# One-hot tables for four node groups per VectorE instruction, stored in interleaved pairs

## The edit

`hot` now runs once for four groups: one tensor-tensor comparison makes the four `hot_key` tables (784 numbers a partition) and one the four `hot_lo` tables (512), where before each table was one tensor-scalar comparison. The four groups lie as two pairs, the two groups of a pair interleaved, so all operands of the comparison are float16 with an innermost run of two neighbouring numbers, and TensorE reads a single table with a step of two elements. The ring is two such sets of four. `count` waits once for four groups. The iota holds each position twice; a plain copy of it (`places`) serves `hot_chunk`. To make room, `ones` and two vectors move to memory of the first phase, with one more small load.

```diff
-HOTS = 4
+HB = 4
+IN = 2
+RING = 2
-        self.iota = mem.sb("iota", [P, KW], F16)
+        self.iota = mem.sb("iota", [P, KW, IN], F16)
-            nc.gpsimd.iota(sh.iota[:], pattern=[[1, KW]], base=0, channel_multiplier=0,
+            nc.gpsimd.iota(sh.iota[:], pattern=[[1, KW], [0, IN]], base=0, channel_multiplier=0,
...
+def ring(g):
+
+    return g // HB % RING
...
-        self.hot_key = sb("f_hot_key", [P, HOTS, KW], F16)
-        self.hot_lo = sb("f_hot_lo", [P, HOTS, P], F16)
+        self.hot_key = sb("f_hot_key", [P, RING, HB // IN, KW, IN], F16)
+        self.hot_lo = sb("f_hot_lo", [P, RING, HB // IN, P, IN], F16)
...
         def count(strip, g):
 
             n = strip.s * SG + g
+            r = ring(g)
             if g % 2 == 0:
                 wait(pe, self.a_built, strip.s * (SG // 2) + g // 2 - 1)
-            pe.wait_ge(self.hot_done, 2 * n + 2)
+            if g % HB == 0:
+                pe.wait_ge(self.hot_done, strip.s * (2 * SG // HB) + 2 * (g // HB) + 2)
             nc.tensor.matmul(self.ps_build[:, g // 2 % 2, (g % 2) * KW:(g % 2 + 1) * KW],
-                             self.hot_lo[:, g % HOTS, :], self.hot_key[:, g % HOTS, :],
+                             self.hot_lo[:, r, g % HB // IN, :, g % IN], self.hot_key[:, r, g % HB // IN, :, g % IN],
                              start=True, stop=True).then_inc(self.counted, 1)
...
         def hot(strip, g):
 
+            if g % HB:
+                return
             n = strip.s * SG + g
-            wait(dve, self.counted, n - HOTS + 1)
-            nc.vector.tensor_scalar(self.hot_key[:, g % HOTS, :], sh.iota[:, 0:KW], sh.key_t[:, bass.ds(n, 1)], None,
-                                    ALU.is_equal).then_inc(self.hot_done, 1)
-            nc.vector.tensor_scalar(self.hot_lo[:, g % HOTS, :], sh.iota[:, 0:P], sh.lo_t[:, bass.ds(n, 1)], None,
-                                    ALU.is_equal).then_inc(self.hot_done, 1)
+            r = ring(g)
+            wait(dve, self.counted, n - (RING - 1) * HB)
+            for hot_t, column, width in ((self.hot_key, sh.key_t, KW), (self.hot_lo, sh.lo_t, P)):
+                keys = column[:, bass.ds(n, HB)].rearrange("p (q g) -> p q g", g=IN)
+                nc.vector.tensor_tensor(hot_t[:, r],
+                                        sh.iota[:, 0:width, :].unsqueeze(1).to_broadcast([P, HB // IN, width, IN]),
+                                        keys.unsqueeze(2).to_broadcast([P, HB // IN, width, IN]),
+                                        ALU.is_equal).then_inc(self.hot_done, 1)
...
-            nc.vector.tensor_scalar(self.hot_dst[:, HOT_COL[j]:HOT_COL[j] + CHUNK_WIDTH[j]], sh.iota[:, 0:CHUNK_WIDTH[j]],
+            nc.vector.tensor_scalar(self.hot_dst[:, HOT_COL[j]:HOT_COL[j] + CHUNK_WIDTH[j]], self.places[:, 0:CHUNK_WIDTH[j]],
                                     sh.chunk_dst[:, bass.ds((strip.s - 1) * CH + j, 1)], None,
                                     ALU.is_equal).then_inc(self.dst_hot, 1)
```

More of the change, by code:

```diff
@@ L76, in __init__ @@
         self.ident16 = mem.sb("ident16", [P, P], F16)
-        self.ones = mem.sb("ones", [P, P])
         self.eps = mem.sb("eps", [P, 1])
-        self.iota = mem.sb("iota", [P, KW], F16)
-        self.vec = mem.sb("vec", [P, 6, D])
+        self.iota = mem.sb("iota", [P, KW, IN], F16)
+        self.vec = mem.sb("vec", [P, 4, D])
         self.key_t = mem.sb("key_t", [P, GW * GP], F16)
@@ L113, in __init__ @@
         sb, sem, ps = part.sb, part.sem, part.ps
+        shared.ones = sb("p_ones", [P, P])
         self.unscale = sb("p_unscale", [P, LAYERS])
@@ L116, in __init__ @@
         self.bound = sb("p_bound", [P, LAYERS])
+        self.affine = sb("p_affine", [P, 2, D])
         self.vec_abs = sb("p_vec_abs", [P, 6 * D])
@@ L191, in magnitudes @@
                                 0x7FFFFFFF, None, ALU.bitwise_and).then_inc(self.abs_done, 1)
-        self.link(dve, nc.vector.tensor_scalar(
-            self.vec_abs[:].bitcast(I32), vec[:].rearrange("p v d -> p (v d)").bitcast(I32), 0x7FFFFFFF, None,
-            ALU.bitwise_and))
+        for first, part in ((0, vec), (4 * D, self.affine)):
+            flat = part[:].rearrange("p v d -> p (v d)")
+            self.link(dve, nc.vector.tensor_scalar(
+                self.vec_abs[:, first:first + flat.shape[1]].bitcast(I32), flat.bitcast(I32), 0x7FFFFFFF, None,
+                ALU.bitwise_and))
         self.link(dve, nc.vector.tensor_reduce(self.vec_max[:], self.vec_abs[:].rearrange("p (v d) -> p v d", v=6),
@@ L230, in scales @@
         link(nc.vector.tensor_tensor(self.c_root[:], self.c_root[:], self.w_unscale[:], ALU.mult))
-        for row, factor in ((1, self.after[:, 1:2]), (2, self.after[:, 2:3]), (4, self.scale[:, 0:1]),
-                            (5, self.scale[:, 0:1])):
+        for row, factor in ((1, self.after[:, 1:2]), (2, self.after[:, 2:3])):
             link(nc.vector.tensor_scalar(vec[:, row, :], vec[:, row, :], factor, None, ALU.mult))
+        for row in range(2):
+            link(nc.vector.tensor_scalar(self.affine[:, row, :], self.affine[:, row, :], self.scale[:, 0:1], None,
+                                         ALU.mult))
     def split_weights(self, dve):
@@ L283, in pieces @@
     def pieces(self, dve, it):
-        nc, vec, xn = self.nc, self.sh.vec, self.x_norm[it % 2]
+        nc, affine, xn = self.nc, self.affine, self.x_norm[it % 2]
         hi, lo = (self.hp[:, 0, it * PT:(it + 1) * PT, part, :] for part in range(2))
@@ L288, in pieces @@
         dve.wait_ge(self.x_normed, it + 1)
-        self.link(dve, nc.vector.tensor_tensor(xn, xn, vec[:, 4:5, :].to_broadcast([P, PT, D]), ALU.mult))
-        self.link(dve, nc.vector.tensor_tensor(xn, xn, vec[:, 5:6, :].to_broadcast([P, PT, D]), ALU.add))
+        self.link(dve, nc.vector.tensor_tensor(xn, xn, affine[:, 0:1, :].to_broadcast([P, PT, D]), ALU.mult))
+        self.link(dve, nc.vector.tensor_tensor(xn, xn, affine[:, 1:2, :].to_broadcast([P, PT, D]), ALU.add))
         self.link(dve, nc.vector.tensor_scalar_max(hi, xn, 0.0))
@@ L368, in _ @@
             sp.dma_start(sh.vec[:].rearrange("p v d -> p (v d)"),
-                         vectors.rearrange("p v d -> p (v d)")).then_inc(params_in, 16)
+                         vectors[:, 0:4, :].rearrange("p v d -> p (v d)")).then_inc(params_in, 16)
+            sp.dma_start(feat.affine[:].rearrange("p v d -> p (v d)"),
+                         vectors[:, 4:6, :].rearrange("p v d -> p (v d)")).then_inc(params_in, 16)
             for it in range(BATCHES):
@@ L475, in _ @@
             nc.vector.tensor_copy(row_i[:], row_f[:]).then_inc(rows_ready, 1)
-            dve.wait_ge(params_in, 16)
+            dve.wait_ge(params_in, 32)
             feat.magnitudes(dve)
@@ L936, in __init__ @@
         self.idx = sb("f_idx", [P, 2, CH], I32)
+        self.places = sb("f_places", [P, P], F16)
         self.pace = sb("f_pace", [P, 2])
@@ L1323, in vector @@
                                          ALU.mult))
+        link(nc.vector.tensor_copy(self.places[:], sh.iota[:, 0:P, 0]))
         for g in range(SG):
```

## The computation

```python
def _sage_conv(x, src, dst, Wl, bl, Wr, num_nodes):
    msg = x[src]
    agg = jax.ops.segment_sum(msg, dst, num_segments=num_nodes)
    deg = jax.ops.segment_sum(jnp.ones((src.shape[0],), x.dtype), dst, num_segments=num_nodes)
    mean = agg / jnp.maximum(deg, 1.0)[:, None]
    return jnp.einsum('nd,od->no', mean, Wl) + bl + jnp.einsum('nd,od->no', x, Wr)

# kernel: two stages, all over the same src, dst
x = layernorm(x + sage_conv(relu(layernorm(x) * gamma + beta), W_l, b_l, W_r))          # layer 0
x = layernorm(x + conv3(relu(conv2(relu(conv1(x))))))                                    # layers 1 to 3
```

## The kernel as it stood

| what | value |
|---|---|
| time, median of 3 runs | 2317.51 us (2316.38 to 2319.93) |
| span of the profiled execution | 2313.4 us |
| mean granted TensorE clock over the span | 0.945 |
| busy: TensorE matmul, weight load | 89%, 78% |
| busy: VectorE, ScalarE, GpSimd | 54%, 24%, 55% |
| 200 to 250 us (first strip built alone, then the dense products begin): TensorE, VectorE busy | 47.45, 45.02 us |
| 700 to 940 us (last built strips of layer 0 and the last strip): TensorE, VectorE busy | 213.48, 162.32 us |
| 1400 to 2300 us (layers 2 and 3): TensorE, VectorE busy | 898.10, 343.68 us |

### One profiled run, no edit

How to read it: one execution, slowest core, us unless ns; L and a number is a source line. 1 busy time by engine, 2 the same in 40 slices (tenths; PEclk the granted TensorE clock), 3 DMA queues, 4 the chain that set the end, 5 groups by cost and what they waited for, 6 DMA issues and landing times. The chain is left out here.

```text
span 2313.4 us, 66193 instructions
## 1 busy us (share of the span) xinstructions
PE 2049.6 (89%) x22544; PEld 1804.4 (78%) x22544; DVE 1246.9 (54%) x5030; ACT 553.2 (24%) x1138; POOL 1280.4 (55%) x1579
## 2 busy tenths in 40 slices
PE   1006998898889897999999999999999999999998
PEld 1003887777778776999999998999999989999997
DVE  6886998798889873333333332333333334444444
ACT  4124554454445441111111111111111111111111
POOL 3303354454445432776666637766666377666663
PEclk8556999999999997999999999999999999999999
DMA  3514545455454465666666656666666566666664
GB/s 130 169 64 110 189 160 179 158 167 185 143 205 152 142 235 196 213 226 215 213 213 213 211 177 234 226 220 217 218 221 219 186 234 238 229 225 226 227 227 138
DMA packets 140907, 448.33 MB, mean 194 GB/s; under 512 B 34880, under 2 KB 91328, under 8 KB 131760
## 3 DMA queue, kind: packets, MB, share of 16 engines
q1 hardware_dynamic: 81088, 283.70, 32.0%
q0 software_dynamic: 59632, 162.22, 23.8%
HBM read 350.56 MB, written 95.25 MB: 193 GB/s over the span
## 5 line engine op out<-in xcount | busy, mean ns | idle before, releaser
L1180 POOL DMA_INDIRECT f_msg<-h_dram,f_idx x1216 | 1163.1, 956 | 336.6 <-issue 305.0
L1087 PE MATMUL f_ps_agg<-f_a,hp 128*128 128x256 f16 (+1 forms) x8232 | 1072.4, 273 | 7.1 <-issue 3.3
L1087 PEld LDWEIGHTS f_ps_agg<-f_a,hp 128*128 128x128 f16 x8232 | 742.8, 99 | 78.6 <-issue 7.6
L1087 PE MATMUL f_ps_build<-f_a,hp 128*128 128x256 f16 (+1 forms) x5096 | 602.6, 269 | 0.0
L1087 PEld LDWEIGHTS f_ps_build<-f_a,hp 128*128 128x128 f16 x5096 | 454.1, 98 | 43.5
L1237 DVE SCALAR_TENSOR_TENSOR f_y<-f_ps_proj,f_c_sum,vec 128x256 f32<-128x256 f32 x196 | 94.5, 482 | 512.8 <-PE f_ps_proj L1036 512.2
L1052 PE MATMUL f_ps_gather<-f_hot_dst,f_msg 128*128 128x64 f16 (+1 forms) x4864 | 350.6, 195 | 21.5 <-DMA f_msg<-h_dram,f_idx 11.6
L1118 ACT ACTIVATE f_a<-f_ps_build 128x392 f16<-128x392 f32 x544 | 270.6, 497 | 365.0 <-PE f_ps_build L1005 353.0
L1052 PEld LDWEIGHTS f_ps_gather<-f_hot_dst,f_msg 128*128 128x128 f16 x4864 | 299.8, 99 | 48.6 <-issue 16.1
L1208 DVE TENSOR_SCALAR f_hot_key<-iota,key_t 128x196 f16<-128x196 f16 x1088 | 300.6, 277 | 53.1 <-PE f_ps_build L1005 35.3
L1210 DVE TENSOR_SCALAR f_hot_lo<-iota,lo_t 128x128 f16<-128x128 f16 x1088 | 291.3, 268 | 1.2 <-issue 1.1
(11 more groups left out here) (127 smaller groups left out, 1011.9 us busy)
## 6 DMA issues: line engine op xcount, KB each, us to landing
f_a<-f_a_dram SPq DMA_DIRECT2D x51, 3136.0 KB
f_a_dram<-f_a SPq DMA_DIRECT2D x17, 3136.0 KB, 10.8
f_msg<-h_dram,f_idx POOLq DMA_INDIRECT x1216
h_dram<-hp SPq DMA_DIRECT2D x147, 128.0 KB
hp<-in_x_dram SPq DMA_DIRECT2D x7, 896.0 KB, 5.5
h_dram<-hp SPq DMA_DIRECT2D x7, 896.0 KB
f_res<-in_x_dram SPq DMA_DIRECT2D x49, 128.0 KB
f_x_dram<-f_res SPq DMA_DIRECT2D x49, 128.0 KB
```

The costliest lines, as they stand in the source:

```text
L1087: last = nc.tensor.matmul(self.ps_sums(strip)[:, k, 0:width], self.hp[:, layer % 2, h, part, k * P:(k + 1) * P], self.a_sb[:, b, h, 0:widt ...
L1180: pool.indirect_dma_start(out=self.msg[:, j, :], out_offset=None, in_=self.h_dram[strip.layer], in_offset=bass.IndirectOffsetOnAxis(ap=sel ...
```

## Measured

New time over old: 0.975, so faster.

The changed kernel takes 2257.27 us (median of 4 runs, 2256.52 to 2262.1) against 2316.95 us for the kernel before (4 runs beside it): 59.7 us less, ratio 0.975 (95% interval 0.9736 to 0.9765). The forecast was 2240 us, in a range of 2190 to 2290 us. The profiled execution has a span of 2260.4 us, against 2313.4 us before; it was the slowest of the four of the changed kernel (2262.1 us), so the two profiles lie 53.0 us apart and not 59.7.

A forecast was written before the change was run, and what follows sets the result against it. The prediction took TensorE, held back by VectorE's queue in layer 0, to set the pace; 2317 us less 70 us beside the dense products and 6 us in the first strip gave about 2240 us, 8 times in 10 between 2190 and 2290.

The forecast's parts named there:

- VectorE's queue held TensorE back in layer 0: Building the adjacency matrix: TensorE sets the pace, held back by VectorE's queue; weight loads wait 29.7 us for `hot_lo` in 240 us.
- Layers 1 to 3: The layers after the adjacency matrix is built: they keep their time.
- The rate: VectorE's float16 pair comparison runs at twice the float32 rate: 0.47 and 0.33 us, 0.80 us for four groups, before 1.40.
- The strongest way to slower: VectorE's comparison runs at one number per 1.05 ns: four groups take 1.48 us, about 2340 us; chance of slower 0.13.
- The step of two at TensorE: TensorE might read every second element of the tables more slowly, eating part of the gain; a smaller risk, no size given.
- The first strip: Layer 0's strip built with nothing beside it: gains up to 6 us, as ScalarE's copies at 0.25 us a group bind next.
- the ceiling: Building beside the dense products, about 665 us: TensorE's idle time and lost clock, 14% of the stretch, some 93 us.
- three quarters: Share of the 93 us counted as gain, 70 us, since other waits stay and the tables come in bursts.

## Looking back

### Why the prediction came out as it did

The main cause of the 59.7 us: the comparison of neighbouring float16 pairs runs at two numbers where the single-rate form does one, so the tables of four groups hold VectorE 0.81 us instead of 1.40, and TensorE, which sets the pace of layer 0, waits less for them. Taking the pairs away, with the number of instructions, the waits and the eight buffers of the change kept, held VectorE 1.49 us and took 2332.03 us, 14 us more than the kernel before and 75 us more than the change. Two other parts of the change help: eight buffers of each table instead of four, worth 15 us by themselves, and the end of pauses of VectorE behind the turns of the loop, told below. How the 59.7 us divide between the three is not shown.

- **That VectorE's queue held TensorE back in layer 0** was right in the main. The stretch in which the matrix is built beside the dense products fell from 628.3 to 580.3 us for the same products, and weight loads waited 17.4 us for their table instead of 62.9. But of the 62.9 us, 18.7 us were five waits behind pauses of VectorE, 4.5 to 5.0 us each, soon after a turn of the loop, for which the profile names no cause; the forecast read all of it as a full queue. With four groups an instruction these pauses were gone, also without the pairs; with the old comparisons and eight buffers they stayed. Layers 1 to 3 kept their time within 1 us, as forecast.
- **The rate.** The forecast took twice the measured float32 rate for a two-input float16 comparison, 0.47 + 0.33 us; 0.47 + 0.34 us was measured. The Trainium skill, VectorE: DVE Perf Modes, "What auto-detection actually checks", says that the doubled mode of a tensor-tensor operation wants every tensor in 16 bits with a step of one. Both runs agree: pairs 0.48 ns a number, a key that stands still innermost 1.07 ns.
- **The strongest way to slower**, one number per 1.05 ns and about 2340 us, did not come, but it was priced well: the kernel in which it was made to happen held VectorE 1.49 us (forecast 1.48) and took 2332 us.
- **The step of two at TensorE**, named as a smaller risk, costs nothing: with a step of one (the counts then mix two groups) the kernel took 2257.59 us. The Trainium skill, SBUF — State Buffer, "Door 1: The DMA port swizzle", says that accesses go at full bandwidth while at least two fall into one line of 16 bytes, eight 16-bit numbers; a step of two keeps four in a line, and the measured 253 against 251 ns a product agrees.
- **The first strip**, built with nothing beside it, gained 4.0 us where up to 6 were forecast; its first table comes 0.9 us later than before, so the building itself gained about 4.9. A set of four groups starts every 1.10 us there, 0.275 us a group instead of the 0.25 that the forecast took from ScalarE's copy of the counts alone.
- **The step that missed is the size of the ceiling, 93 us of "TensorE's idle time and its lost clock".** It counted every idle microsecond of TensorE as if VectorE's tables caused it, and over 665 us, though the last table of layer 0 is made at 850 us, 600 us after the 250 it starts from. Of the 60.6 us of idle time in the building stretch before, only about 26 were waits of products for tables; the turn of the loop over strips (13.3 us in six turns) and most of one wait of 9.0 us for another table were in it too, and both stayed (16.8 and 10.1 us after). Of the clock it counted all that was lost, and 10 of about 24 us came back. With the comparisons cut to a quarter of their width (counts left out) the kernel took 2252.48 us: 66 us saved with the first strip, or some 75 us (an estimate) at the clock of the change, where the forecast's ceiling was 99. Of the 93 us it expected three quarters, 70 us; 48.0 were measured between the two profiles, which lie 6.7 us closer together than the medians. The row that would have sized it was read: the wait of the weight loads for the table, 29.7 us in 240 us and 62.9 us over layer 0, of which 45.5 went.
- **What the forecast left out is the deeper ring**, and the pauses of VectorE named above. It gave the whole gain to the shorter hold. Eight buffers with the old comparisons saved 15 us; the fast comparison of two groups at a time with four buffers saved 33; the same with eight buffers saved 52; the change saved 58. Neither part alone makes the change; whether the two do more together than the sum of 33 and 15 us is within the noise.

The turns of the loop, busy times in the changed kernel in stretches of 6 us (the second of them holds a turn and what follows it):

```profile
538.00:544.00 6.00, 6.00 (x72) 5.51 (x70) 3.71 (x12) 2.77 (x7) 0.00 (x0) 1.00 1.08 454
574.00:580.00 6.00, 4.11 (x27) 3.11 (x28) 3.69 (x14) 0.50 (x1) 0.00 (x0) 0.72 1.00 413
```

and TensorE's timeline there:

```profile
575.80 0.23 PE L1087 MATMUL f_ps_root<-ident 128*128 128x128 f16 x1 [3.21 <-issue]
```

TensorE stands idle for 3.21 us, and the granted clock of the stretch is 0.72, between the levels of 1.2 and 2.4 GHz, where the stretches of full work have 1.00. No cheaper table takes the idle time of the turn away. How long the low clock behind a turn lasts differs: with the comparisons at a quarter of their width, and nearly no waits for tables, it lacked 23 us to full clock over the building stretch, more than the 14 us of the change.

### What to carry to other kernels

Size the gain of a faster helper engine by the waits that name that engine, and take them from the weight loads too, as a product's record can hide short waits: 25.5 us stood on the products and 62.9 us on the weight loads, and 48 us were gained in the stretch where they lie. Over the seven kernels run here, the fall of this wait and the time saved differ by at most 16 us, part of which is the clock. Then look at what the helper did during the longest of these waits: if it stood idle itself, a faster instruction is not what ends them. All idle time of the bounding engine is not a ceiling; loop turns and other tables sit in it. When a tensor-scalar comparison of a hundred or two numbers is mostly fixed cost, several in one tensor-tensor operation paid here only where the operand that changes by group also had neighbouring 16-bit elements innermost (0.81 us against 1.49 for four groups), and the ring has to be deep enough for the bursts between: with half the buffers, and two groups an instruction, 19 us of the gain were missing.

### What the runs showed of the hardware beyond that

An old comparison of 196 numbers held VectorE 0.18 us and one of 128 numbers 0.17: nearly all of it does not depend on the width.

Beside the unpaired comparison GpSimd is slower. From 300 to 780 us an indirect DMA instruction is busy, in that kernel:

```profile
L1197 POOL DMA_INDIRECT f_msg<-h_dram,f_idx x220 | 264.7, 1203 | 59.5 <-issue 53.6 <-POOL f_pace L1194 0.9
```

and in the changed kernel, whose comparisons have the same two inputs in the same memory:

```profile
L1197 POOL DMA_INDIRECT f_msg<-h_dram,f_idx x241 | 232.8, 966 | 65.5 <-issue 58.5
```

1203 against 966 ns, and 952 ns in that same kernel where no tables are built (1000 to 2200 us). With pairs in sets of two it was 989 ns (ring of two) and 1036 ns (ring of four). TensorE's waits for gathered data did not grow with it (5 to 6 us at the end of layer 0 in both kernels), so it cost no time that shows. Whether the two engines contend, and for what, was not tried.
